# A new list of operations for every engine, and the probabilities turned over 113 of 128 rows and columns

## The diff under test

The list is another one: the same operations with the same operands, in another order on every engine (two hundred lines of diff, of which the start and the end are shown). Besides, QROWS = 64 + 49 = 113 takes the place of 128 in the turning of the probabilities: rows 113 to 127 of the input, which no later operation reads, are left out, and so are the same columns of the result and of ScalarE's copy.

```diff
-load_xf:0:0 load_xf:0:1 load_w:0:0 load_w:0:1 load_w:0:7 zero_ffn:0:0 gn_square:0:0 gn_sums:0:0 load_w:0:2 masks:0:0
-zero_prob:0:0 group_mean:0:0 gn_stat:0:0 gn_square:0:1 gn_sums:0:1 zero_e2:0:0 gn_moments:0:0 gn_stat:0:1
-gn_moments:0:1 gn_rstd:0:0 gn_center:0:0 q_bias:0:0 gn_rstd:0:1 gn_scale:0:0 k_bias:0:0 qkv:0:0 gn_center:0:1 qkv:0:1
...
-z_rstd:4:0 base:4:0 combine:4:0 finish:4:0 store_out:4:0
+load_xf:0:0 load_xf:0:1 load_w:0:0 masks:0:0 load_w:0:1 group_mean:0:0 zero_e2:0:0 gn_square:0:0 gn_sums:0:0
+load_w:0:7 gn_stat:0:0 load_xt:0:0 zero_prob:0:0 gn_moments:0:0 load_w:0:2 gn_square:0:1 gn_sums:0:1 gn_rstd:0:0
+load_w:0:3 gn_center:0:0 gn_stat:0:1 zero_v:0:0 gn_scale:0:0 tail_masks:0:0 gn_moments:0:1 q_bias:0:0 qkv:0:0
+gn_center:0:1 gn_rstd:0:1 k_bias:0:0 qkv:0:1 load_xf:1:0 q_out:0:0 load_w:0:4 qkv:0:2 q_out:0:1 zero_ffn:0:0 qkv:0:3
...
+gather:3:3 z_sq:3:5 gate:4:0 combine:3:4 z:4:0 h_out:4:0 gate_copy:4:0 z_rstd:3:5 h_out:4:1 gather:3:4 combine:3:5
+gate_exp:4:0 gate_weights:4:0 gather:3:5 z_sq:4:0 z_rstd:4:0 store_out:3:0 turn_g:4:0 base:4:0 g_out:4:0 combine:4:0
+fold:4:0 finish:4:0 store_out:4:0
...
-        prob_t = sb("prob_t", [P, 2, HEADS // 2, P])
+        prob_t = sb("prob_t", [P, 2, HEADS // 2, QROWS])
...
-                        mm = pe.transpose(to[:, j * P:(j + 1) * P],
-                                          prob[:, p % 2, heads, :].rearrange("p h n -> p (h n)"), ident[:, :])
+                        mm = pe.transpose(to[:, j * QROWS:(j + 1) * QROWS],
+                                          prob[0:QROWS, p % 2, heads, :].rearrange("p h n -> p (h n)"), ident[0:QROWS, 0:QROWS])
...
-                                   bank(s, "turn_probs", i), ACT.Copy).then_inc(prob_t_ready.sem, 1)
+                                   bank(s, "turn_probs", i)[:, 0:4 * QROWS], ACT.Copy).then_inc(prob_t_ready.sem, 1)
```

More of the change, by code:

```diff
@@ L47 @@
 HALF = 64
+QROWS = HALF + N
 QV = 4
@@ L130 @@
 SCHEDULE = """
-load_xf:0:0 load_xf:0:1 load_w:0:0 load_w:0:1 load_w:0:7 zero_ffn:0:0 gn_square:0:0 gn_sums:0:0 load_w:0:2 masks:0:0
-zero_prob:0:0 group_mean:0:0 gn_stat:0:0 gn_square:0:1 gn_sums:0:1 zero_e2:0:0 gn_moments:0:0 gn_stat:0:1
-gn_moments:0:1 gn_rstd:0:0 gn_center:0:0 q_bias:0:0 gn_rstd:0:1 gn_scale:0:0 k_bias:0:0 qkv:0:0 gn_center:0:1 qkv:0:1
-v_bias:0:0 q_out:0:0 load_xf:1:0 qkv:0:2 load_xt:0:0 load_w:0:3 gn_scale:0:1 qkv:0:3 k_out:0:0 qkv:0:4 load_w:0:4
-q_out:0:1 proj_hi:0:0 k_out:0:1 qkv:0:5 q_out:0:2 qkv:0:6 q_out:0:3 gn_sums:1:0 gn_square:1:0 qkv:0:7 k_out:0:2
@@ L136 @@
[L136 to L189, removed]
-attend:3:0 scale_probs:3:2 h_out:0:4 attend:3:1 out_hi:3:0 v1:2:1 out_hi:3:1 out_lo:3:0 ln2_norm:1:0 out_lo:3:1
@@ L191 @@
-scale_probs:3:3 mask1:2:0 turn_probs:3:4 be2_sum:0:0 v1_out:2:1 turn_probs:3:5 shift1:2:0 probs_out:3:4 acc_start:0:0
-turn_probs:3:6 probs_out:3:5 base:1:0 turn_probs:3:7 probs_out:3:6 turn_h:0:5 turn_h:0:6 probs_out:3:7 turn_xf:1:0
-h_out:0:5 turn_h:0:7 turn_xf:1:1 h_out:0:6 project:3:0 exp1:2:0 project:3:1 xf_hi:1:0 xf_hi:1:1 xf_lo:1:0 z:0:0
-residual:3:0 residual:3:1 ln1_rstd:3:0 z:0:1 z_sq:0:0 xf_lo:1:1 h_out:0:7 z_rstd:0:0 combine:0:0 attend:3:2 z_sq:0:1
-attend:3:3 turn_p1:2:0 ln1_shift:3:0 out_hi:3:2 z_rstd:0:1 z:0:2 out_hi:3:3 out_lo:3:2 ln1_norm:3:0 out_lo:3:3
@@ L196 @@
-gather:0:0 combine:0:1 project:3:2 gather:0:1 z_sq:0:2 project:3:3 p1_out:2:0 h1:1:0 z_rstd:0:2 ln1_rstd:3:1
-combine:0:2 be2_sum:0:1 attend1:2:0 h1_sq:1:0 ln1_shift:3:1 residual:3:2 attend1:2:1 ln1_norm:3:1 h1_rstd:1:0
-residual:3:3 z:0:3 ln1_rstd:3:2 h1_scale:1:0 sum1:2:0 ln1_rstd:3:3 acc_start:0:1 turn_xn1:3:0 ln1_shift:3:2 t2:2:0
-gather:0:2 turn_xn1:3:1 z:0:4 xn1_out:3:0 t2:2:1 z_sq:0:3 ln1_shift:3:3 store_t2:2:0 ln1_norm:3:2 z_rstd:0:3
-ln1_norm:3:3 h1:1:1 combine:0:3 z_sq:0:4 xn1_lo:3:0 xn1_out:3:1 turn_xn1:3:2 z_rstd:0:4 turn_xn1:3:3 z:0:5 xn1_out:3:2
@@ L201 @@
-xn1_lo:3:1 gather:0:3 xn1_out:3:3 xn1_lo:3:2 h1_sq:1:1 xn1_lo:3:3 load_t2:2:0 combine:0:4 u:3:0 h1_rstd:1:1 z_sq:0:5
-gather:0:4 h1:1:2 h1_scale:1:1 u_out:3:0 z_rstd:0:5 u:3:1 combine:0:5 h1:1:3 gather:0:5 u_out:3:1 ln2_stats:2:0
-h1_sq:1:2 h1:1:4 store_out:0:0 h1_sq:1:3 h1_rstd:1:2 ln2_rstd:2:0 score1:3:0 h1_sq:1:4 h1_rstd:1:3 h1_scale:1:2
-gate:1:0 mask1:3:0 h1_scale:1:3 ln2_shift:2:0 v1:3:0 shift1:3:0 ln2_norm:2:0 h1_rstd:1:4 h1:1:5 exp1:3:0 base:2:0
-h1_scale:1:4 sum1:3:0 turn_p1:3:0 gate_copy:1:0 h1_sq:1:5 v1:3:1 gate_weights:1:0 v1_out:3:0 h1_rstd:1:5 p1_out:3:0
@@ L206 @@
-turn_h:1:0 v1_out:3:1 turn_h:1:1 gate_exp:1:0 h1_scale:1:5 attend1:3:0 h_out:1:0 turn_h:1:2 turn_h:1:3 h_out:1:1
-t2:3:0 turn_h:1:4 h_out:1:2 turn_h:1:5 turn_g:1:0 h_out:1:3 attend1:3:1 h_out:1:4 turn_h:1:6 h_out:1:5 t2:3:1
-turn_xf:2:0 turn_xf:2:1 xf_hi:2:0 z:1:0 store_t2:3:0 xf_hi:2:1 xf_lo:2:0 g_out:1:0 xf_lo:2:1 h_out:1:6 turn_h:1:7
-z_sq:1:0 be2_sum:1:0 be2_sum:1:1 h1:2:0 h_out:1:7 z_rstd:1:0 h1:2:1 combine:1:0 load_t2:3:0 h1_sq:2:0 acc_start:1:0
-h1_rstd:2:0 z:1:1 acc_start:1:1 h1_sq:2:1 gather:1:0 h1_scale:2:0 z:1:2 h1_rstd:2:1 z_sq:1:1 ln2_stats:3:0 z:1:3
@@ L211 @@
-z_sq:1:2 ln2_rstd:3:0 h1_scale:2:1 z_rstd:1:1 ln2_shift:3:0 ln2_norm:3:0 z_rstd:1:2 h1:2:2 combine:1:1 gather:1:1
-h1:2:3 combine:1:2 h1_sq:2:2 gather:1:2 z_sq:1:3 h1:2:4 h1_sq:2:3 z_rstd:1:3 gate:2:0 h1_rstd:2:2 combine:1:3
-h1_sq:2:4 h1_rstd:2:3 h1_scale:2:2 turn_xf:3:0 gate_copy:2:0 h1_rstd:2:4 h1:2:5 h1_scale:2:3 gather:1:3 h1_scale:2:4
-turn_xf:3:1 turn_h:2:0 xf_hi:3:0 turn_h:2:1 xf_hi:3:1 xf_lo:3:0 z:1:4 h1_sq:2:5 xf_lo:3:1 gate_weights:2:0
-gate_exp:2:0 h1_rstd:2:5 gate:3:0 h1_scale:2:5 z_sq:1:4 turn_h:2:2 gate_copy:3:0 z:1:5 h_out:2:0 z_rstd:1:4 h_out:2:1
@@ L216 @@
-combine:1:4 h_out:2:2 gather:1:4 turn_h:2:3 h1:3:0 h_out:2:3 z_sq:1:5 turn_g:2:0 z:2:0 h1_sq:3:0 z_rstd:1:5 g_out:2:0
-combine:1:5 h1_rstd:3:0 gather:1:5 h1_scale:3:0 turn_h:2:4 turn_h:2:5 z_sq:2:0 h1:3:1 store_out:1:0 h_out:2:4
-z_rstd:2:0 h1:3:2 h_out:2:5 combine:2:0 gate_exp:3:0 h1_sq:3:1 be2_sum:2:0 h1:3:3 h1_sq:3:2 h1_rstd:3:1 acc_start:2:0
-gate_weights:3:0 h1_scale:3:1 h1_rstd:3:2 turn_h:2:6 turn_h:2:7 h_out:2:6 base:3:0 z:2:1 h1_scale:3:2 h1_sq:3:3
-load_t2:4:0 z:2:2 z_sq:2:1 h1_rstd:3:3 gather:2:0 h1_scale:3:3 h_out:2:7 turn_h:3:0 turn_h:3:1 z_rstd:2:1 z_sq:2:2
@@ L221 @@
-h1:3:4 combine:2:1 z_rstd:2:2 z:2:3 ln2_stats:4:0 gather:2:1 h1_sq:3:4 combine:2:2 h_out:3:0 ln2_rstd:4:0 h_out:3:1
-be2_sum:2:1 turn_h:3:2 h1_rstd:3:4 z_sq:2:3 acc_start:2:1 turn_h:3:3 ln2_shift:4:0 h1:3:5 h1_scale:3:4 z_rstd:2:3
-h_out:3:2 gather:2:2 z:2:4 h_out:3:3 combine:2:3 ln2_norm:4:0 gather:2:3 h1_sq:3:5 turn_g:3:0 turn_xf:4:0 z_sq:2:4
-turn_xf:4:1 z:2:5 h1_rstd:3:5 xf_hi:4:0 z_rstd:2:4 h1_scale:3:5 combine:2:4 xf_hi:4:1 z:3:0 g_out:3:0 gather:2:4
-z_sq:2:5 xf_lo:4:0 xf_lo:4:1 z_rstd:2:5 be2_sum:3:0 gate:4:0 z_sq:3:0 acc_start:3:0 turn_h:3:4 z:3:1 combine:2:5
@@ L226 @@
-z_rstd:3:0 gather:2:5 gate_copy:4:0 combine:3:0 h1:4:0 z_sq:3:1 store_out:2:0 h_out:3:4 z_rstd:3:1 gather:3:0
-turn_h:3:5 h1_sq:4:0 turn_h:3:6 h_out:3:5 combine:3:1 turn_h:3:7 z:3:2 h_out:3:6 gather:3:1 h_out:3:7 gate_weights:4:0
-gate_exp:4:0 z:3:3 h1_rstd:4:0 h1_scale:4:0 z_sq:3:2 be2_sum:3:1 z_rstd:3:2 z:3:4 z_sq:3:3 acc_start:3:1 combine:3:2
-z_rstd:3:3 gather:3:2 z:3:5 z_sq:3:4 combine:3:3 z_rstd:3:4 turn_g:4:0 gather:3:3 turn_h:4:0 turn_h:4:1 z_sq:3:5 z:4:0
-combine:3:4 h_out:4:0 z_rstd:3:5 gather:3:4 h_out:4:1 combine:3:5 g_out:4:0 gather:3:5 store_out:3:0 fold:4:0 z_sq:4:0
@@ new lines @@
+gn_scale:0:1 k_out:0:0 v_bias:0:0 qkv:0:4 k_out:0:1 qkv:0:5 q_out:0:2 gn_sums:1:0 qkv:0:6 gn_square:1:0 load_w:0:5
+q_out:0:3 scores:0:0 k_out:0:2 qkv:0:7 add_rpb:0:0 load_w:0:6 row_max:0:0 gn_stat:1:0 k_out:0:3 v_bias_out:0:0
+gn_moments:1:0 shift:0:0 gn_center:1:0 proj_hi:0:0 scores:0:1 proj_bias:0:0 gn_rstd:1:0 exp:0:0 proj_lo:0:0 v:0:0
+add_rpb:0:1 load_xf:2:0 row_max:0:1 scores:0:2 be2_hi:0:0 sum_probs:0:0 shift:0:1 v:0:1 add_rpb:0:2 scale_probs:0:0
+exp:0:1 row_max:0:2 scores:0:3 v_place:0:0 sum_probs:0:1 turn_probs:0:0 v_place:0:1 turn_probs:0:1 add_rpb:0:3
@@ new lines @@
+scale_probs:0:1 m_product:0:0 probs_out:0:0 row_max:0:3 probs_out:0:1 shift:0:2 w1_center:0:0 turn_probs:0:2 m_hi:0:0
+turn_probs:0:3 probs_out:0:2 y_product:0:0 gn_scale:1:0 probs_out:0:3 shift:0:3 exp:0:2 m_lo:0:0 sum_probs:0:2
+attend:0:0 exp:0:3 attend:0:1 qkv:1:0 y_hi:0:0 sum_probs:0:3 scale_probs:0:2 out_hi:0:0 out_hi:0:1 gn_square:2:0
+qkv:1:1 y_lo:0:0 q_out:1:0 out_lo:0:0 scale_probs:0:3 out_lo:0:1 w1_center:0:1 turn_probs:0:4 q_out:1:1 turn_probs:0:5
+probs_out:0:4 project:0:0 residual_bias:0:0 b2_center:0:0 probs_out:0:5 turn_probs:0:6 turn_probs:0:7 probs_out:0:6
@@ new lines @@
+b1_center:0:0 attend:0:2 probs_out:0:7 qkv:1:2 out_hi:0:2 out_lo:0:2 b1_off:0:0 project:0:1 residual:0:0 k_out:1:0
+qkv:1:3 residual:0:1 project:0:2 ln1_rstd:0:0 gn_sums:2:0 attend:0:3 ln1_rstd:0:1 v:1:0 w1_off:0:0 out_hi:0:3
+k_out:1:1 ln1_shift:0:0 out_lo:0:3 ln1_shift:0:1 residual:0:2 project:0:3 w1_off:0:1 ln1_norm:0:0 gn_stat:2:0
```

(57 more changed lines are left out.)

24 lines of the change are left out of this document (added).

## The program it belongs to

```python
x = x + _L0_conv_ref(_gn(x), ...)                 # group norm; 16-head attention inside an image, bias rpb
#   q, k, v = ...; attn = softmax(q @ k.T + bias); out = attn @ v; out @ proj_w.T + proj_b
t = _to_tokens(x)
t = t + _L1_attn_ref(_ln_t(t), wq, wk, wv, wo)    # layer norm; one-head causal attention inside an image
t = t + _L1_ffn_ref(_ln_t(t), gate_W, ...)        # layer norm; 4 experts, the best 2 of each token
#   expert: relu(layernorm(t @ w1 + b1) * g1 + be1) @ w2 + b2, layernorm again, * g2 + be2
#   out = sum over the 2 best of softmax weight * expert output, + input
```

## Baseline

| | before |
|---|---|
| time, median of 2 runs | 293.63 us (293.35 to 293.91) |
| the profiled execution's own time | 274.9 us |
| its span, slowest core | 272.7 us (cores 270.4 to 272.7) |
| TensorE (PE) busy | 246.7 us, 90% |
| ScalarE (ACT) busy | 203.6 us, 75% |
| VectorE (DVE) busy | 191.5 us, 70% |
| GpSimd (POOL) busy | 189.3 us, 69% |
| granted TensorE clock, mean by core | 0.982 to 0.989 |

### Its profile

One profiled execution on the slowest core, in us unless ns is written; L12 is line 12 of the kernel. 1 busy time (PEld: TensorE's weight loads), 2 busy tenths in 40 slices (PEclk: granted clock), 3 DMA queues, 4 the chain that ended last, 5 costly groups with the idle time before them and its releaser, 6 DMA issues. The chain is left out here.

```text
span 272.7 us, 6799 instructions; the slowest of 8 cores (270.4 to 272.7 us)
## 1 busy us (share of the span) xinstructions
PE 246.7 (90%) x2278; PEld 203.2 (74%) x2278; DVE 191.5 (70%) x511; ACT 203.6 (75%) x538; POOL 189.3 (69%) x200
## 2 busy tenths in 40 slices
PE   0697979989999789999999999999999999999961
...
DVE  2647799999999988988676476735554646536772
ACT  3195466877795569988999865979879889895660
POOL 8609687576797299898786555775068566877693
PEclk9997999999999999999999999999999999999995
...
## 3 DMA queue, kind: packets, MB, share of 16 engines
...
## 5 line engine op out<-in xcount | busy, mean ns | idle before, releaser
L1081 PE MATMUL ring_ps<-w,h 128*128 128x256 f32 x192 | 45.3, 379 | 0.0
L1081 PEld LDWEIGHTS ring_ps<-w,h 128*128 128x128 f32 x192 | 36.4, 190 | 5.1
L2044 POOL TENSOR_TENSOR acc<-acc,tmp 128x256 f32<-128x256 f32 x48 | 35.0, 730 | 7.5 <-issue 1.8
L1977 POOL TENSOR_TENSOR logit<-logit,lmax 128x784 f32<-128x784 f32 x16 | 25.4, 1587 | 10.0 <-DVE lmax L1633 10.0
L1984 POOL TENSOR_TENSOR prob<-prob,rden 128x784 f32<-128x784 f32 x16 | 27.8, 1743 | 6.4 <-DVE rden L1642 6.4
L1889 POOL TENSOR_TENSOR z_r<-z_ss,minus_half 128x2 f32<-128x2 f32 (+1 forms) x25 | 17.4, 695 | 19.2 <-ACT z_sq_out L1397 19.2
L1397 ACT ACTIVATE z_sq_out<-ring_ps,root_eps 128x256 bf16<-128x256 f32 x48 | 22.3, 473 | 10.9 <-PE ring_ps L1081 10.0
L844 PE MATMUL ring_ps<-xn,wqkv 128*128 128x392 f32 (+2 forms) x80 | 26.1, 474 | 2.1 <-DVE xn L1612 2.1
L1855 DVE TENSOR_TENSOR z_s<-z_r,g_w 128x2 f32<-128x2 f32 x24 | 7.9, 327 | 27.8 <-POOL z_r L1889 22.3
L1340 ACT ACTIVATE h_sq_out<-ring_ps,root_eps 128x256 bf16<-128x256 f32 x48 | 22.7, 487 | 4.2 <-PE ring_ps L773 3.5
L1889 POOL TENSOR_TENSOR h_r<-h_ss,minus_half 128x2 f32<-128x2 f32 (+1 forms) x25 | 17.4, 698 | 8.9 <-ACT h_sq_out L1340 8.9
...
## 6 DMA issues: line engine op xcount, KB each, us to landing
...
```

The source lines that it names most:

```text
L1081: mm = pe.matmul(to[:, e * C:(e + 1) * C], h[:, row, tok], w2[:, row, :], start=False, stop=(e == 1 and c == CC - 1))
L1977: pool.tensor_tensor(logit[:, p % 2, :, :], logit[:, p % 2, :, :], lmax[:, p % 2, :].unsqueeze(2).to_broadcast([P, HEADS, N]), ALU.subtrac ...
L2044: pool.tensor_tensor(mine, mine, tmp[:, n % SLOTS, :], ALU.add).then_inc(combined.sem, 1)
```

## A guess before measuring

TensorE was taken to set the time; gains of about 1.5 + 1 + 2 + 0.5 = 5 us of 272.7 us (1.8%), carried over to timed runs of 293.63 us, gave 288.3 us, range 282.5 to 294.5 us.

## Timing with the edit

The edit cost 7.4% of the run time.

| | before | after |
|---|---|---|
| time, median | 289.5 us (10 runs, 273.5 to 293.93) | 296.5 us (11 runs, 292.84 to 300.4) |
| ratio of undisturbed runs, after to before | 1 | 1.0743, interval 1.0667 to 1.0818 |
| granted TensorE clock by core, profiled execution | 0.982 to 0.989 | 0.947 to 0.973 |
| core 0, profiled execution: span | 270.4 us | 285.8 us |
| core 0: TensorE busy | 245.6 us | 252.6 us |

The change makes the kernel 7.4% slower. One thing is needed to read the numbers: some executions are disturbed, with a lower clock on the cores of one die (one of the kernel before took 306.58 us, four of its cores at 0.81 to 0.89), and I count the 293.63 us known at the prediction among these, since the others take 274 us, so the change costs about 20 us.

The account below looks back on a forecast made before the run.

Parts of the forecast that it names:

- TensorE sets the time: Whole kernel: TensorE busy 246.7 of the 272.7 us span, so only cuts to its work or idle time gain.
- The turning, 1.5 us: Turning of the probabilities on TensorE: 113 columns for 128 save some 0.015 us each over 128 turns, 1.5 us likely.
- The start, 1 us: Kernel start: first part's moments ahead of second part's sums, first projections up to 2 us sooner, counted as 1 us.
- The middle, 2 us: Middle: scores wait 4.1 us in all for VectorE's add that frees their buffer; new interleaving may win about half, 2 us.
- The end, 0.5 us: Kernel end: the fold waits 3.1 us for the last tile's chain, kept behind the same gathers; gain 0 to 1 us.
- The other side, priced at 295 us: In-order engine lists: three or four stalls of 1 to 1.4 us behind late data eat the gain; slower by over 2%: 0.08.

## Looking back

### Why the prediction was wrong

**The main cause.** The new list brings VectorE's small operations on SBUF data into the time of GpSimd's large elementwise operations. VectorE then waits for the end of the GpSimd operation, its list falls behind, and TensorE, which runs a list of its own, waits for VectorE. With GpSimd's large operations replaced by small ones of about the same length, in the same places of the lists (their part of the computation left out), the new list took 272.07 us and the old one 270.56 us: the gap of 20 us shrank to 1.5 us. In the new list's trace of core 0, a scaling of two columns that took 0.17 us by itself took 2.69 us and ended with GpSimd's operation. VectorE's operations that lasted over 0.4 us longer than the shortest of the same kind and shape lost 30.0 us there, and 8.4 us with the old list: the difference is about the whole of VectorE's extra busy time, 21.0 us.

The Trainium skill, page "SBUF — State Buffer", section "SBUF: two separate sides", calls the pair of ports that GpSimd and certain VectorE operations share an exclusive lock, not a split of bandwidth: whichever starts first has it for the whole instruction, and the other fully blocks. The trace agrees for that scaling, which ended 0.02 us behind GpSimd's subtraction; it differs for GpSimd's power operation, inside which a VectorE subtraction between SBUF tiles took its usual 0.69 us.

**TensorE sets the time, and a change gains only what it takes off TensorE's work or idle time.** This first step failed. That TensorE was busy for 90% of the span and VectorE for 70% is an average over the run. On core 0 of the kernel before, from 60 to 100 us, VectorE was busy for 38.1 of 40 us, more than TensorE's 37.8: there VectorE had hardly any slack. The new list added 21.0 us to VectorE's busy time, with the same 511 instructions, and the stretch in which VectorE is nearly full became longer: from 100 to 150 us VectorE was busy for 47.8 of 50 us, where it had been 39.0, and TensorE for 43.1, where it had been 49.5. The kernel became about 20 us longer. I had counted TensorE's instructions, which stay the same in number, and had not asked whether VectorE's would keep their durations beside GpSimd's.

**The turning, 1.5 us.** The mechanism was right and the term too large: TensorE's busy time for the turning over 113 rows and columns fell by 1.5 us on core 0, and with that alone, in the old order, the kernel took 273.84 us, 0.9975 of before, a gain of 0.7 us.

**The start, 1 us.** The moments of the first part were to be taken sooner, and the first projections with them. On core 5 the moments came at 5.51 in place of 7.04 us and the first projections at 8.52 in place of 9.49, as argued, but it didn't last. The forecast had not looked at the second block's data, for which VectorE waited until 18.3 to 22.1 us by core, where it had been 13.6 to 16.6. The new list issues five loads ahead of that one which stood behind it before (tokens and four weights of the second attention); that they made it late is likely, and no run tested it alone. On core 5 ScalarE waited 3.09 us for these data and came late to the copies of k, and the second scores waited 2.13 us. By 25 us TensorE had been busy for 14.65 us on core 0 where it had been 15.70 before.

**The middle, 2 us.** The wait that I named, of the scores for VectorE's add, did shrink, from 4.1 to 1.3 us in all. But on core 0 from 40 to 205 us the new list had seven other waits of 0.8 to 2.1 us, six of them for VectorE. The forecast looked at the waits that the old list had and not at those that a new one can make. With GpSimd's large operations made small, TensorE's named waits in this stretch were 0.7 us in all with the new list and 3.8 us with the old: these waits shrink as hoped when GpSimd holds VectorE less, though the kernel as a whole still gained nothing.

**The end, 0.5 us.** The fold of the last tile no longer waited 3.1 us, and a wait of 2.1 us on core 0 and 2.8 us on core 5 for the gate's weights of that tile took its place: 0.3 to 1.0 us less, about what was counted.

**The other side, priced at 295 us.** It said that an operation in front of late data stalls all behind it, at three or four stalls of 1 to 1.4 us. That happened at the start, with the second block's data. In the middle, in-order lists did carry the delay on, but the source was another: VectorE's operations drawn out beside GpSimd. With that and the clock it was some 20 us, far more than the 5 us of loss that I had allowed for, and its chance of 0.08 was too low.

**The clock.** The prediction left it out. Of the 15.4 us by which core 0 became longer, 7.0 are longer busy time of TensorE and 8.4 more idle time; on core 5, the slowest, it is 12.8 and 9.8 of 22.6 us. TensorE runs the same instructions on both cores, at a mean granted clock of 0.973 and 0.947. On core 5 the clock fell to its lower level (0.5, 1.2 GHz) five times ahead of the tail, as windows show (PE busy with count, granted clock, share of the DMA engines, GB/s):

```profile
24.00:28.00 4.00, 3.38 (x34) 0.51 0.86 199
28.00:32.00 4.00, 4.00 (x52) 0.64 0.92 289
52.00:56.00 4.00, 4.00 (x65) 0.65 0.00 0
88.00:92.00 4.00, 4.00 (x44) 0.61 0.00 0
132.00:136.00 4.00, 4.00 (x19) 0.66 0.01 4
208.00:212.00 4.00, 3.49 (x12) 0.55 0.00 0
```

Each fall has idle time of TensorE in it or just ahead of it: 2.13 us (ended at 24.6 us), 1.82 (50.3), 1.47 (87.6), 2.06 (131.8) and 1.57 (206.7). But the clock doesn't fall behind each such wait. Core 0 had the third and the fourth of them too, 1.48 and 2.06 us, ended at 85.5 and 128.2 us, and its clock stayed at 1.00:

```profile
88.00:92.00 4.00, 4.00 (x104) 1.00 0.08 22
128.00:132.00 4.00, 3.79 (x24) 1.00 0.01 2
```

With GpSimd's large operations made small the clock rose to 0.966 to 0.990 by core, from 0.947 to 0.973, so most of the lost clock came back when the waits went. Why one core loses it behind a wait and another doesn't stays open.

**The absolute number.** I carried 293.63 us over; the kernel before takes 274 us. On that base the forecast of 1.8% less means 269 us, and 294.6 us (1.0743 times 274.2) would be the measured one. The profiled execution's 274.9 us, which I had noted, was the sounder base. That the other side had named 295 us is chance: on the base of 293.63 us it meant hardly any change.
